# Layer 2's routing: the inverse deviation by Newton rounds on VectorE in place of GpSimd's power, and the ranks' step moved to the head of a turn

**Trace summary.** One profiled execution on the slowest core, in us unless ns is written; L12 is line 12 of the kernel. 1 busy time (PEld: TensorE's weight loads), 2 busy tenths in 40 slices (PEclk: granted clock), 3 DMA queues, 4 the chain that ended last, 5 costly groups with the idle time before them and its releaser, 6 DMA issues. The chain is left out here.

```text
span 1787.2 us, 41686 instructions
## 1 busy us (share of the span) xinstructions
PE 1566.3 (88%) x12957; PEld 1321.5 (74%) x12957; DVE 1061.4 (59%) x4172; ACT 986.5 (55%) x2966; POOL 767.1 (43%) x1339
## 2 busy tenths in 40 slices
PE   7978899997867999899999798869999978999593
PEld 5756677776757998788888566659999975667473
DVE  7933433336855777599999765533333328884461
ACT  5854444445755776566666343316666645552472
POOL 6710000003435876211111377765556543665475
PEclk9989999998988999799999699989999988885797
DMA  3300000001003332000000411122222224311331
GB/s 110 96 1 1 1 1 1 1 1 28 2 1 108 108 102 73 1 3 3 2 3 3 140 47 47 48 67 66 72 72 72 73 62 124 92 56 33 85 100 46
DMA packets 115354, 87.17 MB, mean 49 GB/s; under 512 B 22173, under 2 KB 106032, under 8 KB 115140
## 3 DMA queue, kind: packets, MB, share of 16 engines
q1 hardware_dynamic: 101044, 58.09, 11.8%
q0 software_dynamic: 12800, 26.01, 4.4%
q10 hardware_dynamic: 1296, 0.41, 0.1%
HBM read 56.31 MB, written 28.67 MB: 48 GB/s over the span
## 5 line engine op out<-in xcount | busy, mean ns | idle before, releaser
L1372 ACT ACTIVATE FEAT<-BANKS,FEAT 128x128 f32<-128x128 f32 x544 | 155.5, 368 | 81.8 <-PE BANKS L1325 81.8
L1217 POOL DMA_INDIRECT scratch_made<-FEAT x136 | 147.8, 1087 | 118.8 <-DVE FEAT L1511 116.0
L1072 ACT ACTIVATE EXP<-BANKS,NEGMAX 128x128 f32<-128x128 f32 x512 | 139.3, 383 | 60.1 <-DVE NEGMAX L1084 60.0
L441 ACT ACTIVATE gates<-BANKS,EXP 128x64 f32<-128x64 f32 x384 | 97.4, 314 | 112.3 <-PE BANKS L418 112.3
L418 PEld LDWEIGHTS BANKS<-AUX,EXP 128*128 128x128 f32 x768 | 95.4, 191 | 69.7 <-DVE AUX L465 69.6
L1325 PE MATMUL BANKS<-FEAT 128*128 128x128 f32 x1088 | 145.1, 277 | 0.0
L1334 PE MATMUL BANKS<-AUX,FEAT 128*128 x1088 | 143.8, 275 | 0.4 <-ACT FEAT L1372 0.4
L1209 POOL DMA_INDIRECT scratch_sent<-FEAT,POS x128 | 124.6, 974 | 38.3 <-issue 37.5
L1001 POOL COPY EXP<-AUX 128x32 f32<-128x32 f32 x256 | 42.4, 212 | 219.2 <-PE BANKS L1047 219.2
L1325 PEld LDWEIGHTS BANKS<-FEAT 128*128 128x128 f32 x1088 | 133.7, 194 | 0.0
L504 POOL TENSOR_SCALAR NEG<-MV 128x4 f32<-128x4 f32 x16 | 3.7, 228 | 302.8 <-DVE MV L177 302.8
(11 more groups left out here) (381 smaller groups left out, 4102.4 us busy)
## 6 DMA issues: line engine op xcount, KB each, us to landing
EXP<-in_L_ffn_W SPq DMA_DIRECT2D x128, 128.0 KB, 2.1
FEAT<-scratch_sent SPq DMA_DIRECT2D x136, 64.5 KB
EXP<-scratch_made SPq DMA_DIRECT2D x32, 256.0 KB, 3.3
FEAT<-scratch_sent SPq DMA_DIRECT2D x72, 67.5 KB, 1.8
X<-in_x SPq DMA_DIRECT2D x16, 256.0 KB, 2.9
STAGE<-in_adj SPq DMA_DIRECT2D x16, 256.0 KB, 3.4
scratch_sent<-FEAT,POS POOLq DMA_INDIRECT x192, 2.3
scratch_made<-FEAT POOLq DMA_INDIRECT x136
```

The source lines that it names most:

```text
L441: act.activation(gates[:, at, sp_, :], PS[2 * at + par][:, u * B:(u + 1) * B], f, bias=wr["b" + gate]).then_inc(done, 1)
L1072: last = act.activation(tile(EXS[:, par], 4 * k + n), tile(PS[j], c), ACT.Exp, bias=NEGMAX[:, par, 4 * k + n:4 * k + n + 1])
L1217: pool.indirect_dma_start(out=made2, out_offset=bass.IndirectOffsetOnAxis(ap=XI_I[:, t % R_IN, H:ROW2], axis=0), in_=YO[:, t % R_OUT, :], ...
L1372: last = act.activation(tile(HR[:, t % R_H], c), tile(PS[2 + t % 2], c), ACT.Gelu, bias=BT[:, c, t:t + 1])
```

**Old kernel.**

- median of 3 runs: 1787.58 us (1785.42 to 1789.91)
- the profiled execution: 1788.95 us, span 1787.2 us, granted TensorE clock 0.925
- busy: TensorE / VectorE / ScalarE / GpSimd: 1566.3 / 1061.4 / 986.5 / 767.1 us
- routing stage, first and last start of a scatter (L1209): 1020.4 and 1196.5 us
- starts of the power (L185) of groups 13, 14 and 15: 1122.34, 1133.76 and 1145.19 us
- 1100 to 1175 us: busy TensorE / VectorE / ScalarE / GpSimd: 67.23 / 38.92 / 26.09 / 58.36 of 75 us

**Computes.**

```
x = x + _L2_ffn_ref(_layernorm(x, axis=-1), ...)

def _layernorm(x, axis=-1, eps=1e-05):
    m = jnp.mean(x, axis=axis, keepdims=True)
    v = jnp.var(x, axis=axis, keepdims=True)
    return (x - m) / jnp.sqrt(v + eps)

def _L2_ffn_ref(x, Wr, W1s, b1s, W2s, b2s, W1p, b1p, W2p, b2p):
    B, S, D, F, E, K = (8, 1024, 128, 512, 8, 2)
    gelu = lambda t: jax.nn.gelu(t, approximate=False)
    shared = gelu(x @ W1s + b1s) @ W2s + b2s
    rw = jax.nn.softmax(x @ Wr, axis=-1)
    topw, topi = jax.lax.top_k(rw, K)
    topw = topw / jnp.sum(topw, axis=-1, keepdims=True)
    mask = jnp.sum(jax.nn.one_hot(topi, E, dtype=topw.dtype) * topw[..., None], axis=-2)
    h = gelu(jnp.einsum('bsd,edf->bsef', x, W1p) + b1p)
    priv = jnp.einsum('bsef,efd->bsed', h, W2p) + b2p
    routed = jnp.einsum('bsed,bse->bsd', priv, mask)
    return shared + routed
```

**Modification.** GpSimd's `dev` goes. VectorE gets a part `deviation` behind `stats` with the same lag: it adds epsilon, shifts the bits of the sum right by one, subtracts them from a constant for a first guess, and runs three Newton rounds of three instructions each, twelve instructions of 128x4 in all, each waiting for the one before. `norm` waits for the third round. In VectorE's list of a turn `place` moves from behind `norm` to the head.

```
-                def dev(i):
-                    inverse_deviation(pool, i, i % 2, MV, RS, s.mv, s.var, s.rstd)
-
...
-                in_turn(NG, [(0, dev), (4, send)])
+                in_turn(NG, [(4, send)])
...
+                def deviation(i):
+                    x, y, z = (RS[:, i % 2, k, :] for k in range(3))
+                    bits_x, bits_y = (RS[:, i % 2, k, :].bitcast(INT32) for k in range(2))
+                    v.wait_ge(s.mv, i + 1)
+                    v.tensor_tensor(x, MV[:, i % 2, :, 1], epsilon[:], ALU.add).then_inc(s.var, 1)
+                    v.wait_ge(s.var, i + 1)
+                    v.tensor_scalar(bits_y, bits_x, 1, None, ALU.arith_shift_right).then_inc(s.guess, 1)
+                    v.wait_ge(s.guess, 8 * i + 1)
+                    v.tensor_scalar(bits_y, bits_y, -1.0, 1597463007.0, ALU.mult, ALU.add).then_inc(s.guess, 1)
+                    for k in range(3):
+                        v.wait_ge(s.guess, 8 * i + 2 * k + 2)
+                        if k:
+                            v.wait_ge(s.rstd, 3 * i + k)
+                        v.tensor_tensor(z, y, y, ALU.mult).then_inc(s.guess, 1)
+                        v.wait_ge(s.guess, 8 * i + 2 * k + 3)
+                        v.scalar_tensor_tensor(z, z, -0.5, x, ALU.mult, ALU.mult).then_inc(s.guess, 1)
+                        v.wait_ge(s.guess, 8 * i + 2 * k + 4)
+                        v.scalar_tensor_tensor(y, z, 1.5, y, ALU.add, ALU.mult).then_inc(s.rstd, 1)
+
                 def norm(i):
...
-                    v.wait_ge(s.rstd, i + 1)
+                    v.wait_ge(s.rstd, 3 * i + 3)
...
-                in_turn(NG, [(0, stats), (1, norm), (4, place), (2, top), (3, choice), (6, add), (4, tables)])
+                in_turn(NG, [(4, place), (0, stats), (0, deviation), (1, norm), (2, top), (3, choice), (6, add), (4, tables)])
```

More of the change, by code:

```diff
@@ L1110, in program @@
         layer()
-        s = sems("rt2", "w blank ctab raw mv var rstd xn x_ps xT lg_ps lg top idx idf d th w2 oh m ms car rk rb pp pf pos ids "
+        s = sems("rt2", "w blank ctab raw mv var guess rstd xn x_ps xT lg_ps lg top idx idf d th w2 oh m ms car rk rb pp pf pos ids "
                  "twin sent sent0 sent1 sent2 sent3 sent4 sent5 sent6 h_ps gelu y add "
```

**Outcome.** New time over old: 1.015, so slower.

The changed kernel took 1813.99 us (median of 9 runs, 1808.66 to 1823.78) where the kernel before took 1788.37 us in runs beside it: a ratio of 1.015, 95% interval 1.0125 to 1.0175. It is slower by 26 us. Its profiled execution took 1815.04 us, with a span of 1813.0 us and a granted TensorE clock of 0.922.

What follows compares the result with a forecast made beforehand. The prediction took a new VectorE-TensorE loop of 11.7 to 12.0 us a turn to bound the routing stage. Its terms summed to 12 to 14 us later, taken as 11 us: 1798.5 us, range 1788 to 1806.

Steps and rivals of the forecast that it cites:

- The main cause: Routing stage: place first in VectorE's turn makes a loop with TensorE of 11.7 us, longer than the 11.42 us before.
- VectorE's leg: VectorE's part of the loop: normalisation and place 2.0 us, statistics 1.35 us, twelve dependent instructions about 2.4 us.
- TensorE's leg: TensorE's part of the loop, from its transposes to the end of the ranks: 5.8 us.
- some turns at the lower clock: Loop of VectorE and TensorE: 11.7 us a turn, about 12.0 us with some turns at TensorE's lower clock.
- The start of the stage: Routing stage: four added deviations delay the first scatter about 6 us; second place about 12 to 13 us after the first.
- The end of the stage: Behind the loop, four groups' scatters of 10.1 us end at 1210 to 1212 us, 12 to 14 us later than before.
- The allowance: End of the sum: allowing for a shorter loop, a slowdown of 11 us was taken instead of 12 to 14 us.

**Why the prediction had the direction and the mechanism and missed the size.**

The prediction was 1798.5 us, range 1788 to 1806; the changed kernel took 1813.99. The forecast slowdown of 11 us was 26 us.

**The main cause, forecast rightly.** VectorE's first work of a turn became the place, which turns a group's ranks into row numbers. The ranks come from TensorE's turn just before, which itself cannot start before VectorE's last normalisation. With statistics and twelve Newton instructions between that place and the next normalisation, each turn became one round of two legs: VectorE's, from the place to the normalised rows that TensorE transposes, and TensorE's, from these transposes to the ranks for the next place. In a usual turn that was 6.02 + 7.08 = 13.10 us, against the 11.42 us that GpSimd's scatters and power had set. With the place put back behind the normalisation, and all twelve instructions kept, the kernel took 1786.73 us: 27 us less, the whole loss. With the place moved to the head alone, and the power left on GpSimd, it took 1789.16 us against 1787.43 of the kernel before, no change that can be told. Neither half by itself cost anything that can be told; the two together do, since only then do VectorE and TensorE form a loop that outlasts the 11.42 us of before.

**What makes it a loop** is that an engine cannot go round a waiting part. The place waited 59.0 us in all for the ranks, and the statistics and the Newton rounds behind it, which need nothing from TensorE, stood with it. The Trainium skill, PSUM — Partial Sum Buffer, section "Engine vs sequencer instructions", says that the queues of ScalarE, VectorE and GpSimd are strictly first in, first out. The trace agrees: in each of the turns that have a place, the statistics start behind it (in one of them the place at 1115.74 us, the statistics at 1116.56 us).

**VectorE's leg** was put at 5.75 us, 2.4 of it for the twelve instructions. It measured 6.02 and 2.5 us. This step held, and where the clock stayed full the whole loop took 11.83 us. (The forecast wrote 11.7 for its loop, where its terms, 5.75 and 5.8, add up to 11.55.)

**The step that failed is TensorE's leg.** It was put at 5.8 us, and the loop at 11.7 us, about 12.0 with some turns at the lower clock. It measured 7.05 to 7.24 us in eight of ten turns, and the loop averaged 12.9 us over the eleven turns from the second place on: about 1 us a turn too little in the sum, 10 to 14 us in all. The cause is the granted clock, a mean of 0.76 over such a leg. Eleven turns of 11.7 us would have taken 13.7 us less than they did; the eight slow legs, 1.3 us each, are 10 us of that, the first of the eleven turns, with a gap of 6.05 us and a clock of 0.72 behind it, 1.9 us more. The forecast gave no number of slow turns and no reason for one. The 0.3 us that it added is worth one slow leg in four; in the kernel before it was three in nine, where TensorE's gap before its transposes was at most 2.0 us. The loop itself made that gap 2.4 us.

Two matmuls that nothing reads, put into the gap, cut it to 0.69 us: every leg of the ten turns behind it took 5.8 us, the turn 11.83 us, and the kernel 1805.85 us, so that 8 to 10 of the 26 us were won back by adding work. The rest, some 16 to 18 us, is the loop at the full clock, its two slow first turns and the later start. One Newton round in place of three cut VectorE's leg by 1.3 us, the gap to 1.14 us and the turn by 2.53 us, half of it through the clock, and that kernel took 1786.54 us. The Trainium skill, TensorE: Matmul & The Clock Gate, section "HAM oscillation — how this bites in real kernels", tells of a kernel whose waits for data, of 3 to 5 us, let the clock fall again and again, so that the work after each wait starts slow. The trace agrees for the loop's long gap of 6.05 us: the clock fell within it, and the leg started at 0.50. The usual gaps of 2.2 to 2.4 us are shorter than the page's waits, and the clock fell all the same, but mostly later: in five of the eight slow legs it was still 1.00 over the first 0.7 us, and in the one that began at 1121.75 us it was 1.00 up to 1123 us and 0.50 from 1124 to 1126 us. What was measured here decides.

**The start of the stage** was put 6 us later and came 7.8 us later (first scatter 26.0 us into the stage, 18.2 before), and the second place came 14.1 us after the first, not 12 to 13. The two together are 3 to 4 us, against the 10 us of the slow legs.

**The end of the stage** held: behind the loop the last four groups' scatters, 10.1 us a group, were to run one after the other, and they did, so that the delay of group 12's place went whole into the end of the stage. The stage's last scatter came 27.5 us later in the stage than before, and the kernel took 26 us longer.

**The allowance** at the end, "for a shorter loop", took 11 us where the terms summed to 12 to 14, and went the wrong way. A trace in which some turns already fell to the lower clock was a reason to widen upwards.

**What to carry to other kernels.**

Before a part that waits for another engine is moved to the head of a turn, follow its wait back: if its source waits for something that this same engine makes later in its turn, every instruction between the two becomes part of the turn's length, whatever slack the engine shows. Put such a part behind the work that feeds the other engine, and work that needs nothing from it in front. And price TensorE's leg of a new loop at the lower clock as well, because the loop's own idle gap can bring it. Look for that gap in the loop as it will be, not in the kernel as it is.

**What the runs showed of the hardware.**

- TensorE's granted clock behind gaps before its transposes. A dip is a leg from transposes to ranks at a mean clock of about 0.76; it costs this leg 1.3 us or more. With gaps of 0.7 us (two extra matmuls in the gap) and 0.9 to 1.5 us (one Newton round), none of ten turns each had a dip; with about 2.0 us, three of five in the kernel before and two of five with the place alone moved to the head; with 2.2 to 2.4 us, eight of ten in the changed kernel; with 3.3 to 6.1 us, four of four, one in the second full turn of each kernel with the place at the head. Behind 4.8 to 6.1 us the leg started at 0.50; behind 2.2 to 2.4 us the clock was still 1.00 over the first 0.7 us of five of the eight slow legs, and fell within them. Filling the gap took the dips away. In these kernels a shorter gap also means that TensorE is busy for more of the turn, so which of the two counts is not shown, nor is the gap at which dips begin.
- Extra matmuls can shorten a kernel: 1.88 us of work a turn, whose result nothing reads, took 1.3 us off most turns and 8 to 10 us off the kernel.
- On VectorE a dependent instruction of 128x4 came every 0.20 to 0.27 us, the twelve of them in 2.5 us; GpSimd's one power of 128x4 takes 1.04 us. Moving it saved GpSimd, the busier of the two in this stage's turns, 1.3 us a turn for 2.5 us on VectorE.
